# Differences of h from GpSimd to VectorE, normalisation to ScalarE, and two VectorE steps moved, in a graph-network batch loop

### Which function is being tuned?

```python
xc = jnp.transpose(x, (0, 2, 1))
h = jax.nn.relu(_bn(_conv1d(xc, conv1_w, 0), bn1_g, bn1_b, bn1_m, bn1_v))
h = _bn(_conv1d(h, conv2_w, 8), bn2_g, bn2_b, bn2_m, bn2_v)       # 17 taps
x_conv = jnp.transpose(jax.nn.relu(h + xc), (0, 2, 1))
s = x @ w_se.T + b_se                                             # 3 scores per node
sq = jnp.sum(s * s, axis=-1)
dist = sq[:, :, None] + sq[:, None, :] - 2.0 * jnp.einsum('bnd,bmd->bnm', s, s)
A = jnp.exp(-dist) * mask
msg = jax.nn.relu(x @ w_msg.T + b_msg)
x_nmp = jnp.einsum('bnm,bmd->bnd', A, msg)
x_in = jnp.concatenate([x_conv, x_nmp], axis=-1)
gi = x_in @ w_ih.T + b_ih
gh = x @ w_hh.T + b_hh
r = jax.nn.sigmoid(gi_r + gh_r)
z = jax.nn.sigmoid(gi_z + gh_z)
nn_ = jnp.tanh(gi_n + r * gh_n)
out = layernorm(x + (1.0 - z) * nn_ + z * x)                      # over the 128 features
```

### What was edited?

Five edits. `outer_differences` and `both_differences` of graph b+1 run on VectorE, in steps 4 and 5, in place of GpSimd, which keeps the remainders (`..._low`). The first four chunks of the layer normalisation, formerly VectorE's, go to ScalarE, ahead of the other four. The remainders of the messages (`msg_low`) are made in step 0 of the batch that uses them instead of step 6 or 7 of the one before. `y_inner` of step 7 stands ahead of the mask of that step instead of behind it. In the first batch `msg_high` on ScalarE goes behind `both_operands`.

```diff
@@ -855,14 +855,13 @@
                         msg_parts_high(1 - p)
                     if c == 6 and not last:
                         ee_high(b + 1, True)
-                    if c == 7 and first:
-                        act.wait_ge(w_gates_lo_set, 2)
-                        msg_high(b + 1, 1 - p, False)
                     if c == 6 and not first:
                         a_high(b, c)
                     if c == 7 and not last:
                         both_operands(b + 1)
                     if c == 7 and first:
+                        act.wait_ge(w_gates_lo_set, 2)
+                        msg_high(b + 1, 1 - p, False)
                         msg_parts_high(1 - p)
                     if c == 1 and not first:
                         act_r(b - 1)
@@ -886,6 +885,7 @@
                     if c == 4 and first:
                         w_sum_high(3)
                     if c == 7 and not first and not last:
+                        norm_apply(b - 1, 0)
                         norm_apply(b - 1, 1)
 
             x_high(0, 0, False)
@@ -1191,6 +1191,8 @@
                     y_corners(b, p, 1, True)
                 if c == 5:
                     y_mid(b, p)
+                if c == 7:
+                    y_inner(b, p)
                 mask(b, c)
                 if c == 0:
                     negative_corners_low()
@@ -1210,14 +1212,17 @@
                     outer_differences_low(dve, b)
                     w_sum_low(2)
                     w_sum_low(3)
+                if c == 4:
+                    dve.wait_ge(h_f_set, b + 2)
+                    dve.wait_ge(e2_lo_set, b + 1)
+                    outer_differences(dve, b + 1)
                 if c == 5:
                     messages_and_s(b + 1, True, False)
                     score_rows(b + 1)
+                    dve.wait_ge(he_lo_set, b + 1)
+                    both_differences(dve, b + 1)
                 if c == 6:
                     gates_low()
-                if c == 7:
-                    y_inner(b, p)
-                    msg_low(b + 1, 1 - p)
 
             def last_batch(b, p, c):
 
@@ -1237,6 +1242,7 @@
                 if c == 6:
                     a_low(b, c)
                 if c == 0:
+                    msg_low(b, p)
                     c_low(b - 1)
                     n_low(b - 1)
                 if c == 2:
@@ -1285,18 +1294,19 @@
                         a_low(b, c - 1)
                         blend(b - 1)
                         y_corners(b, p, 1, False)
+                        dve.wait_ge(h_f_set, b + 2)
+                        dve.wait_ge(e2_lo_set, b + 1)
+                        outer_differences(dve, b + 1)
                     if c == 5:
                         score_rows(b + 1)
                         y_mid(b, p)
+                        dve.wait_ge(he_lo_set, b + 1)
+                        both_differences(dve, b + 1)
                     if c == 6:
                         norm_measure(b - 1, (0, NC))
                         norm_variance(b - 1, (0, NC))
                     if c == 6:
-                        msg_low(b + 1, 1 - p)
                         a_low(b, c)
-                    if c == 7:
-                        y_inner(b, p)
-                        norm_apply(b - 1, 0)
 
 
             dve.memset(h_f[:, :, 0:PAD4], 0.0)
@@ -1432,12 +1442,6 @@
                 if not first:
                     outer_differences_low(pool, b)
                 if not last:
-                    pool.wait_ge(h_f_set, b + 2)
-                    pool.wait_ge(e2_lo_set, b + 1)
-                    outer_differences(pool, b + 1)
-                if not last:
-                    pool.wait_ge(he_lo_set, b + 1)
-                    both_differences(pool, b + 1)
                     both_differences_low(pool, b + 1)
                 if not first:
                     norm_scale(b - 1)
```

### What does the profiler show before the change?

How to read it: one execution, slowest core, us unless ns; L and a number is a source line. 1 busy time by engine, 2 the same in 40 slices (tenths; PEclk the granted TensorE clock), 3 DMA queues, 4 the chain that set the end, 5 groups by cost and what they waited for, 6 DMA issues and landing times.

```text
span 408.6 us, 6435 instructions
## 1 busy us (share of the span) xinstructions
PE 392.9 (96%) x2188; PEld 323.9 (79%) x2188; DVE 331.8 (81%) x558; ACT 242.5 (59%) x304; POOL 129.2 (32%) x96
## 2 busy tenths in 40 slices
PE   8999899999999999999999999999999999999991
PEld 8877588887888778888788877887788887888781
DVE  6999973999569985799848996599957998567875
ACT  2972585546855577447856477644784568553552
POOL 1006503066303543065130662126430552300112
PEclk9999999999999999999999999999999999999996
DMA  7744253223713345322641237132352125321011
GB/s 231 282 139 156 78 180 104 85 71 115 246 51 103 104 116 192 103 64 90 224 135 53 101 98 259 54 103 93 111 207 96 58 103 164 132 68 51 0 53 51
DMA packets 21824, 48.26 MB, mean 118 GB/s; under 512 B 2352, under 2 KB 11440, under 8 KB 21680
## 3 DMA queue, kind: packets, MB, share of 16 engines
q1 hardware_dynamic: 21808, 48.06, 35.4%
HBM read 43.85 MB, written 4.19 MB: 118 GB/s over the span
## 4 chain that ended last, share of the span: by engine, by line
PE 52%; DVE 31%; issue 14%; ACT 2%; DVEq 0%; POOL 0%; ACTq 0%; POOLq 0%
PE ps_m L386 22%; PE ps_c L444 11%; DVE a_f L929 6%; PE ps_n L414 6%; PE ps_n L418 4%; DVE gates L1086 3%; PE ps_s L398 3%; DVE stats L1097 3%; DVE gates L1081 2%; DVE ab L1036 2%; DVE a_lo L934 2%; DVE gates L1075 2%; PE ps_n L616 2%; DVE ab L1014 2%; PE ps_s L386 1%
## 5 line engine op out<-in xcount | busy, mean ns | idle before, releaser
L692 ACT ACTIVATE a_f<-ps_s 128x1024 f32<-128x1024 f32 x64 | 65.8, 1029 | 97.3 <-PE ps_s L398 96.7
L929 DVE TENSOR_TENSOR a_f<-a_f,adj_ring 128x1024 f32<-128x1024 f32 x64 | 80.0, 1249 | 38.4 <-ACT a_f L692 38.3
L444 PE MATMUL ps_c<-d_hi,w_hi 128*128 128x256 f32 x320 | 88.6, 285 | 3.8 <-DVE ab L1036 3.6
L444 PE MATMUL ps_c<-d_lo,w_hi 128*128 128x256 f32 x320 | 88.1, 283 | 0.0
L444 PE MATMUL ps_c<-d_hi,w_lo 128*128 128x256 f32 x320 | 88.1, 283 | 0.0
L444 PEld LDWEIGHTS ps_c<-d_hi,w_hi 128*128 128x128 f32 x320 | 59.2, 189 | 8.9 <-issue 4.1
L444 PEld LDWEIGHTS ps_c<-d_lo,w_hi 128*128 128x128 f32 x320 | 59.5, 189 | 2.2
L444 PEld LDWEIGHTS ps_c<-d_hi,w_lo 128*128 128x128 f32 x320 | 59.4, 189 | 1.0
L418 PE MATMUL ps_n<-a_f,msg 128*128 128x512 f32 x116 | 54.5, 592 | 0.0
L181 POOL TENSOR_TENSOR e_f<-h_f 128x520 f32<-128x520 f32 x7 | 12.0, 1719 | 125.6 <-ACT h_f L713 98.9
L398 PE MATMUL ps_s<-score_r,score_l 128*128 128x512 f32 x128 | 48.3, 458 | 1.7 <-ACT score_r L765 1.7
(11 more groups left out here) (233 smaller groups left out, 805.5 us busy)
## 6 DMA issues: line engine op xcount, KB each, us to landing
adj_ring<-adjT_in SPq DMA_DIRECT2D x64, 512.0 KB, 3.3
x_f<-xT_in SPq DMA_DIRECT2D x8, 512.0 KB, 3.9
x_gate<-xT_in SPq DMA_DIRECT2D x8, 512.0 KB, 4.7
out<-gates SPq DMA_DIRECT2D x32, 128.0 KB, 1.9
gates<-w_c_in SPq DMA_DIRECT2D x1, 1024.0 KB, 5.6
msg<-w_hh_in SPq DMA_DIRECT2D x1, 192.0 KB, 6.8
msg<-w_ih_in SPq DMA_DIRECT2D x1, 192.0 KB, 6.6
x_gate<-w_ih_in SPq DMA_DIRECT2D x1, 192.0 KB, 6.8
```

The costliest lines, as they stand in the source:

```text
L444: return pe.matmul(ps_c[:, at:at + T], w_at(w_lo if s == 2 else w_hi, k, t), (d_lo if s == 1 else d_hi)[:, d, t:t + T], start=begins, stop ...
L692: act.activation(a_f[c % ABUF][:], ps_s[:], ACT.Exp, scale=-1.0).then_inc(exp_done, 1)
L929: dve.tensor_tensor(a_f[c % ABUF][:], a_f[c % ABUF][:], adj_ring[:, c % SLOTS, :], ALU.mult).then_inc(masked, 1)
```

### How fast was the old version?

| | before |
|---|---|
| time, median of 3 runs | 408.99 us (408.64 to 409.49) |
| profiled execution: time, and span on the core | 410.9 us, 408.6 us |
| mean granted clock of TensorE | 0.992 |
| TensorE matmul (PE) busy | 392.9 us, 96% |
| VectorE (DVE) busy | 331.8 us, 81% |
| ScalarE (ACT) busy | 242.5 us, 59% |
| GpSimd (POOL) busy | 129.2 us, 32% |
| mask, L929, one of 64 | 1249 ns |
| chain that ended last | PE 52%, DVE 31%, issue 14%, ACT 2% |

### Did it help?

About level: a run takes 0.48% more time than it did.

The changed kernel takes 411.05 us (median of 5 runs, 410.77 to 411.41) against 409.17 us before (408.64 to 409.49): a ratio of 1.0048, interval 1.0036 to 1.0061. It is slower by half a per cent.

The account below looks back on a forecast made before the run. TensorE, 96% busy, was taken to bound the kernel, so only its waits could go: 409.0 - 1.7 (first batch) - 0.6 (six batches) = 406.7 us, between 404.3 and 409.3; faster 0.68, same 0.17, slower 0.15.

Parts of the forecast that it names:

- TensorE's wait of 0.6 us for `y_inner`: At six batch ends, 3.6 us in all; forecast to go at its place, as y_inner moves ahead of a 1.25 us mask.
- about 1 us was forecast: VectorE, step 7: y_inner expected about 1 us earlier, the norm's variance about where it was, most of it given back.
- The differences: VectorE takes them on for about 3.0 us; the blend's 1.1 us stall, with smaller ones, should vanish.
- The four chunks more: ScalarE: about 1.4 us of added work fills the idle 1.30 us before c_full; act_hn ends near 250.4 as before.
- A way to slower: VectorE's stalls stay, variance and act_hn come about 1 us later, middle batches lose 0.8 us each: 412.1 us; slower 0.15.
- 0.1 us gained per batch: Middle batches: TensorE, 0.6 us ahead, then waits at gate r for act_hn, leaving 0.6 us gained in six.
- gate r 0.26 us behind `act_hn`: TensorE, middle batch: gate r said to start at 250.61, only 0.26 us after act_hn ends.
- 1.7 us gained once: First batch: TensorE's wait for score operands goes whole, since msg_high no longer stands ahead of both_operands on ScalarE.

### Why was the prediction wrong?

The forecast was 406.7 us (404.3 to 409.3), faster; the kernel took 411.05 us, against 409.17 us before.

**The main cause.** With all eight chunks of the normalisation on ScalarE, the work of one batch closes a loop that is longer than TensorE's own work: gates r, z and n on TensorE; `pre_n` (the sum that goes into gate n's tanh), blend and variance on VectorE; power and shift on GpSimd; eight chunks, `exp`, `c_full`, `c_high`, `n_high` and `act_hn` on ScalarE; and gate r again. It takes 48.45 us, and TensorE's own work 47.45, so that TensorE waits some 0.95 us for `act_hn` in each of six batches. With four of the chunks given back to VectorE and the rest of the change kept, that wait was gone, the batch took 47.45 us, and the kernel 404.54 us, 1.2% faster than before the change (ratio 0.9878, 0.9844 to 0.9913).

**Why slower than before, and not just no faster.** From gate r to gate r it was 48.04 us in the kernel before, where the loop, through VectorE, was already closed but for 0.09 us, and 48.45 after; 0.37 of these 0.41 us are GpSimd's power and shift. The change took the message remainders away from VectorE behind the variance; the power there then starts beside an instruction of 1.23 us instead of one of 0.69 us, and takes 2.57 us instead of 2.05. With the remainders alone put back the power took 2.04 us, the batch 47.87 us (the shift became shorter too, 0.20 us in place of 0.81) and the kernel 408.27 us, 2.8 us less than the full change. It took both edits to lose time: the eight chunks on ScalarE, put alone into the kernel before, gave 408.42 us, and the change without them 404.54.

**What was right.** TensorE's wait of 0.6 us for `y_inner` at the batch ends was forecast to go, and went; `y_inner` started 1.9 us earlier behind gate r (38.08 us in place of 39.95), where about 1 us was forecast. The differences were forecast to be paid by the stalls that they had caused: from `pre_n` to the end of the variance it was 19.94 us before and 19.92 after, and giving the differences back to GpSimd left TensorE's wait as it was (410.35 us in all). The four chunks more were to fill the idle 1.30 us on ScalarE, and did: from the shift to the end of `act_hn` it was 7.86 us before and 7.85 after. A way to slower was named, with `act_hn` late, and the lateness put down to VectorE's stalls; `act_hn` was late, but by GpSimd's power.

**The step that failed in the middle batches.** The forecast counted 0.1 us gained per batch, 0.6 us in six; it was 0.37 us lost, 2.2 us in six. It took the leg from the variance to the first chunk as constant without asking what would run on VectorE beside the power once the remainders had left; that leg grew from 3.17 to 3.54 us. It also set gate r 0.26 us behind `act_hn`, from a piece of the chain; the timeline shows 0.09 us. That small gap, and a wait of 0.6 us for `y_inner` in the same batch of 48.1 us, said that two limits lay side by side, and that removing one gains next to nothing.

**The step that failed in the first batch.** The forecast counted 1.7 us gained once, from a wait of 1.7 us before the second batch in the profiled execution. That execution lasted 410.9 us where the median was 408.99: it had a collision of VectorE and GpSimd in the first batch (a VectorE instruction of 3.19 us in place of 0.95). Profiled again, the unchanged kernel took 408.66 us without this wait. From TensorE's first scores to gate r of the second batch it took 42.02 us in that execution and 41.95 in the changed kernel: next to nothing was gained there. The first batch's edit alone (`msg_high` behind the score operands) gave 409.75 us, a loss of 0.15% (ratio 1.0015, 1.0004 to 1.0026).

**The sum, remade.** From gate r of the second batch to that of the eighth it is 288.65 us in the second profile of the kernel before (55.94 to 344.59) and 290.88 after (56.55 to 347.43): 2.23 us more over six batches, as much as six times the 0.37 us of GpSimd's leg. What else these two executions differ by stands before the first scores (13.92 and 14.60) and behind the last gate r (61.9 and 62.2 us), where no edit is. The miss of 4.35 us is thus, to 0.2 us, the 1.7 us of the first batch, the 0.6 us that were not gained and the 2.2 us that were lost.

### What carries over to other kernels?

When a wait of the busiest engine is to be removed, follow the loop that the engines close over one whole iteration, and look for idle time in it: here 0.09 us were left in a batch of 48.1 us, while TensorE's own work took 47.45, so work could not be added to a leg of it without asking which wait it fills, however idle the engine looked (ScalarE was 59% busy). Before a single wait seen in one profile is put into a sum, compare that execution's own time with the median; here it was 1.9 us longer, and the single wait was 1.7 us. When an instruction is moved off VectorE, look at what GpSimd does at that moment: here the longer instruction that followed in its place made GpSimd's power 0.52 us longer.

### What did the runs show of the hardware?

What a small GpSimd instruction took hung on what stood beside it on VectorE. The shift of 128x8 elements took 0.20 us beside `y_inner`, which reads one operand from PSUM, and 0.81 and 0.97 us beside the mask, which reads both from SBUF. The power of 128x8 ended 1.50, 1.49 and 1.50 us (the kernel before, the changed one, the one with the remainders put back) after the end of the VectorE instruction that was running at its start, and that instruction had both operands in SBUF each time; in the last batch of the kernel before it took 2.71 us, and again ended 1.49 us after such an instruction (386.47 to 387.70). The power of 128x4 in the tail, with 0.49 us of idle time before it, took 1.01 us. The Trainium skill, in "SBUF — State Buffer", section "SBUF: two separate sides", says that the two engines share a port pair which is locked for a whole instruction, on VectorE's side by one with two SBUF inputs; this case's rows agree for GpSimd as the side that waits, by the numbers above. That GpSimd's power holds the ports for all of its time does not show: `a_low` on VectorE, with two SBUF inputs, took its usual 1.21 us from 240.08 in the kernel before, while the power ran on to 241.45.

VectorE lost time too: the blend took 2.33 us with GpSimd's differences beside it and 1.22 without. Which of the two waits can differ between executions of one program: in the first batch of the kernel before, VectorE's remainder of the gate weights took 3.19 us and GpSimd's remainder of the differences 3.25 us in one execution, and 0.95 and 4.55 us in another, with 410.9 and 408.66 us for the whole kernel. GpSimd's had started first both times, by 0.87 and 0.85 us, while a mask ran on VectorE:

```profile
42.36 3.25 POOL L194 TENSOR_TENSOR d_lo<-d_f,d_hi 128x1040 fp32r<-128x1040 f32 x1 [1.18 <-ACT d_hi L721]
```
```profile
42.14 4.55 POOL L194 TENSOR_TENSOR d_lo<-d_f,d_hi 128x1040 fp32r<-128x1040 f32 x1 [1.20 <-ACT d_hi L721]
```
